# MLP jobs in one block behind the expert tiles, and expert outputs read plainly one group ahead

## The diff under test

The eight MLP jobs follow directly on the 23 tiles, so there are 31 positions instead of 40. For groups 2 to 7 all steps are set at fixed distances ahead of their MLP job, and groups 0 and 1 have steps inside the tiles. The first outputs are read plainly, into a new buffer `y1`, and VectorE adds both. GpSimd's instructions follow no steps any more: the second outputs of group g+1 are issued before the root of group g, the first outputs behind it, with the MLP root of group g-1 between the second and the third of those. The loads of the context and of the MLP weights move from ahead of the tiles to behind the first loads of tiles 7 and 8, and the folding of key and value weights (`FOLDS`) and the preparation of MLP weights start later.

```diff
-    MLP_AT = (24, 26, 28, 31, 33, 35, 36, 39)
-    JOBS = [("tile", j) for j in range(TILES)] + [None] * (MLP_AT[-1] + 1 - TILES)
-    for g, p in enumerate(MLP_AT):
-        JOBS[p] = ("mlp", g)
+    JOBS = [("tile", j) for j in range(TILES)] + [("mlp", g) for g in range(GROUPS)]
...
-    GATHER_EVERY, GATHERED = 9, 8
-    FIRST_PREPARED, LORA = 11, {(13, 1): 0, (17, 0): 1}
+    ATTENTION = {0: (72, 74, 77, 79, 83, 85), 1: (80, 82, 83, 86, 88, 89)}
+    LATER = (-12, -10, -10, -9, -8, -7)
+    MLP_NORM, MLP_TURN = -5, 1
+    FIRST_PREPARED, LORA = 12, {(14, 1): 0, (18, 0): 1}
...
-    FOLDS = {s: i for i, s in enumerate([*range(15, 52, 3), 59, 62, 65])}
+    FOLDS = {s: i for i, s in enumerate([*range(22, 56, 3), 62, 65, 68, 77])}
...
-            self.gather[g] = max(stored, self.gather[g - 1] + self.GATHER_EVERY) if g else stored
-            self.stat[g] = self.gather[g] + self.GATHERED
...
+            first = FCH * self.AT["mlp", g]
+            steps = self.ATTENTION.get(g, [first + n for n in self.LATER])
+            self.stat[g], self.norm[g], self.turn[g], self.scores[g], self.prob[g], self.out[g] = steps
+            self.mlp_norm[g] = first + self.MLP_NORM
...
                             dve.wait_ge(y_first[g], 16 * GB)
+                            own(nc.vector.tensor_tensor(x[:, batches(g), :], x[:, batches(g), :], y1[g % 2][:, :, :], ALU.add))
                             dve.wait_ge(y_second[g], 16 * GB)
...
-                            nc.gpsimd.indirect_dma_start(x[:, g * GB + b, :], None, ys_dram[:, :], rows, compute_op=ALU.add)\
+                            nc.gpsimd.indirect_dma_start(y1[g % 2][:, b, :], None, ys_dram[:, :], rows)\
                               .then_inc(y_first[g], 16)
...
-                    for s in range(PLAN.POSITIONS):
-                        for g in PLAN.groups(PLAN.out, s):
-                            root(g, m_mv, m_veps, m_rstd, m_var, m_root)
-                        for g in PLAN.groups(PLAN.stat, s):
-                            root(g, a_mv, a_veps, a_rstd, a_var, a_root)
-                        for g in range(GROUPS):
-                            if PLAN.gather[g] <= s < PLAN.gather[g] + GB:
-                                for i in range(2):
-                                    k = 2 * (s - PLAN.gather[g]) + i
-                                    gather(g, k // GB, k % GB)
+                    gather_second(0)
+                    for b in range(GB):
+                        gather(0, 0, b)
+                    for g in range(GROUPS):
+                        ahead = g + 1 < GROUPS
+                        if ahead:
+                            gather_second(g + 1)
+                        attention_root(g)
+                        for b in range(GB):
+                            if b == GB // 2 and g:
+                                mlp_root(g - 1)
+                            if ahead:
+                                gather(g + 1, 0, b)
+                    mlp_root(GROUPS - 1)
...
+                            if n + BUFS == EARLY:
+                                sp.dma_start(ctx_one[0:CDIM, :, :], d["ctxT"].rearrange("c (b t) -> c b t", b=BATCH)).then_inc(ctx_back, 16)
...
+                            if n + BUFS == EARLY + 1:
+                                sp.dma_start(quant[:, 0, :], d["w_fcT"]).then_inc(quant_in, 16)
```

More of the change, by code:

```diff
@@ L105 @@
 class Plan:
-    MLP_AT = (24, 26, 28, 31, 33, 35, 36, 39)
-    JOBS = [("tile", j) for j in range(TILES)] + [None] * (MLP_AT[-1] + 1 - TILES)
-    for g, p in enumerate(MLP_AT):
-        JOBS[p] = ("mlp", g)
+    JOBS = [("tile", j) for j in range(TILES)] + [("mlp", g) for g in range(GROUPS)]
     AT = {job: p for p, job in enumerate(JOBS) if job}
     POSITIONS = FCH * len(JOBS)
-    GATHER_EVERY, GATHERED = 9, 8
-    FIRST_PREPARED, LORA = 11, {(13, 1): 0, (17, 0): 1}
+    ATTENTION = {0: (72, 74, 77, 79, 83, 85), 1: (80, 82, 83, 86, 88, 89)}
+    LATER = (-12, -10, -10, -9, -8, -7)
+    MLP_NORM, MLP_TURN = -5, 1
+    FIRST_PREPARED, LORA = 12, {(14, 1): 0, (18, 0): 1}
     RANK, POS, TOTAL, OPENED, START, LIES, ROWS, TABLE = 0, 1, 5, 6, 9, 10, 13, 14
-    FOLDS = {s: i for i, s in enumerate([*range(15, 52, 3), 59, 62, 65])}
+    FOLDS = {s: i for i, s in enumerate([*range(22, 56, 3), 62, 65, 68, 77])}
     def __init__(self):
-        self.gather, self.stat, self.norm, self.turn, self.scores, self.prob, self.out, self.mlp_norm = ({} for _ in range(8))
+        self.stat, self.norm, self.turn, self.scores, self.prob, self.out, self.mlp_norm = ({} for _ in range(7))
         for g in range(GROUPS):
-            stored = FCH * (self.AT["tile", tiles_before(g) - 1] + 1) + 4
-            self.gather[g] = max(stored, self.gather[g - 1] + self.GATHER_EVERY) if g else stored
-            self.stat[g] = self.gather[g] + self.GATHERED
[L125 to L135, removed]
+            first = FCH * self.AT["mlp", g]
+            steps = self.ATTENTION.get(g, [first + n for n in self.LATER])
+            self.stat[g], self.norm[g], self.turn[g], self.scores[g], self.prob[g], self.out[g] = steps
+            self.mlp_norm[g] = first + self.MLP_NORM
     def job(self, p):
@@ L150, in turns @@
     def turns(self, s):
-        kind, n = self.job(s // FCH + 2) if s % FCH == 2 else (None, None)
+        p, c = divmod(s, FCH)
+        kind, n = self.job(p + 2) if c == 2 else self.job(p + self.MLP_TURN) if c == 0 else (None, None)
+        if kind != {2: "tile", 0: "mlp"}.get(c):
+            kind = None
         return [(kind, n)] * (kind is not None) + [("attention", g) for g in range(GROUPS) if self.turn[g] == s]
@@ L1337, in rest @@
             yo = [sb(f"yo{i}", [P, GB, DIM]) for i in range(2)]
-            y2 = [sb(f"y_second{i}", [P, GB, DIM]) for i in range(2)]
+            y1, y2 = ([sb(f"{n}{i}", [P, GB, DIM]) for i in range(2)] for n in ("y_top", "y_second"))
             b_fc, b_row = sb("b_fc", [P, FCH]), sb("b_row", [1, GTOK])
@@ L1399, in _, with turn @@
                     turned_last, out_last = [], []
-                    def turn(kind, n, p):
+                    def turn(kind, n):
                         if turned_last:
@@ L1483, in lora @@
                             pe.wait_ge(small_in, 16 * len(smalls))
-                            pe.wait_ge(t_val_out, 5)
+                            pe.wait_ge(t_val_out, 4)
                             nc.tensor.matmul(att_ps[:, :], a_fc[:, :], bT_fc[:, :], start=True, stop=True).then_inc(lora_mm, 1)
@@ L1487, in lora @@
                             pe.wait_ge(lora_used, 1)
-                            pe.wait_ge(t_val_out, GROUPS)
+                            pe.wait_ge(t_val_out, GROUPS - 1)
                             for c in range(FCH):
@@ L1503, in fold @@
                             pe.wait_ge(t_val_out, i - GROUPS)
-                        if i == GROUPS + 5:
+                        if i == GROUPS + 4:
                             pe.wait_ge(lora_used, 1)
+                        if i == GROUPS + 7:
+                            pe.wait_ge(lora_used, 2)
                         if i < GROUPS:
@@ L1516, in _ @@
                     route_logits()
-                    turn("tile", 0, 0)
-                    turn("tile", 1, 1)
+                    turn("tile", 0)
+                    turn("tile", 1)
                     for s in range(AHEAD):
@@ L1527, in _ @@
                         for kind, n in PLAN.turns(s):
-                            turn(kind, n, p + 2)
+                            turn(kind, n)
                         if s == PLAN.RANK:
@@ L1542, in _ @@
                         for g in PLAN.groups(PLAN.scores, s):
-                            pe.wait_ge(lora_used, 2)
+                            pe.wait_ge(t_val_out, GROUPS)
                             pe.wait_ge(a_xT, g + 1)
@@ L1624, in _ @@
                         for kind, n in PLAN.turns(s):
-                            turned(kind, n, p + 2)
+                            turned(kind, n, PLAN.AT.get((kind, n)))
                         for g in PLAN.groups(PLAN.scores, s):
@@ L1748, in _ @@
                         for g in PLAN.groups(PLAN.mlp_norm, s):
-                            if g < GROUPS - 1:
-                                normalise_mlp(g)
+                            normalise_mlp(g)
                         split(s + AHEAD)
@@ L1791, in _ @@
                                                     AX.X, ALU.max, negate=True).then_inc(a_max, 1)
-                        if s == PLAN.mlp_norm[GROUPS - 1]:
-                            normalise_mlp(GROUPS - 1)
                         for g in PLAN.groups(PLAN.prob, s):
@@ L1807, in own, with stored_and_free @@
                         pool.wait_ge(p_own2, taken.next(p_own2))
-                    def gather(g, n, b):
-                        if n == 0 and b == 0:
-                            for i in range(2):
-                                pool.wait_ge(y_stored[i], 16 * ((tiles_before(g) + 1 - i) // 2))
-                            if g > 1:
```

(41 more changed lines are left out.)

## The computation

```python
x = x + tanh(g_xattn[0]) * attention16(layernorm(x), ctx)       # 16 heads, LoRA, image tokens
x = x + tanh(g_ffn[0])   * moe(layernorm(x))                    # 8 experts, top 2
x = x + tanh(g_xattn[1]) * attention1(layernorm(x), ctx)        # one head: scores, softmax, values
x = x + tanh(g_ffn[1])   * mlp(layernorm(x))                    # 128 -> 512 -> 128, gelu

def moe(x):                       # two experts per token, each 128 -> 512 -> 128 with gelu
    out = einsum('eth,te->th', y, combine)
```

## The kernel as it stood

| what | value |
|---|---|
| time, median of 3 runs | 882.81 us (878.34 to 887.95) |
| the profiled execution: its time, its span | 884.07 us, 882.1 us |
| TensorE busy, whole span | 778.1 us (88%) |
| VectorE, ScalarE, GpSimd busy | 629.4, 526.9, 405.4 us |
| TensorE busy, 600 to 697 us | 97.00 of 97.00 us, clock 0.99 |
| TensorE busy, 697 to 745 us | 35.35 of 48 us, clock 0.94 |
| TensorE busy, 745 to 800 us | 38.55 of 55 us, clock 0.87 |
| TensorE busy, 840 to 882 us | 32.21 of 42 us, clock 0.88 |
| start of VectorE's add of the second outputs, groups 0 to 7 | 697.45, 719.73, 740.77, 759.72, 778.84, 798.66, 822.53, 841.21 us |

### Its profile

One profiled execution on the slowest core, in us unless ns is written; L12 is line 12 of the kernel. 1 busy time (PEld: TensorE's weight loads), 2 busy tenths in 40 slices (PEclk: granted clock), 3 DMA queues, 4 the chain that ended last, 5 costly groups with the idle time before them and its releaser, 6 DMA issues. The chain is left out here.

```text
span 882.1 us, 14037 instructions
## 1 busy us (share of the span) xinstructions
PE 778.1 (88%) x4417; PEld 644.5 (73%) x4417; DVE 629.4 (71%) x1902; ACT 526.9 (60%) x952; POOL 405.4 (46%) x638
## 2 busy tenths in 40 slices
PE   4979999999999999999999984988999977766786
PEld 4769888888888789788888873766888755554554
DVE  3778989889889888898888873864677875433432
ACT  0746676666666667666666653765777675354341
POOL 0025446657566557565666471400001556666510
PEclk8979999999999999999999996998999998996789
DMA  7623014224233233243331106976666732222101
GB/s 177 182 58 113 28 52 128 82 62 142 77 108 104 72 123 93 55 140 86 104 101 42 51 24 250 254 217 217 215 200 211 219 104 64 43 42 43 32 17 36
DMA packets 47456, 96.26 MB, mean 109 GB/s; under 512 B 13828, under 2 KB 29767, under 8 KB 42471
## 3 DMA queue, kind: packets, MB, share of 16 engines
q1 hardware_dynamic: 39511, 86.88, 33.0%
q0 software_dynamic: 7680, 8.43, 4.3%
q10 hardware_dynamic: 192, 0.06, 0.0%
HBM read 73.51 MB, written 46.52 MB: 136 GB/s over the span
## 5 line engine op out<-in xcount | busy, mean ns | idle before, releaser
L1184 POOL TENSOR_TENSOR prob<-expd,inv 128x464 f32<-128x464 f32 (+1 forms) x256 | 144.8, 585 | 171.3 <-DVE inv L1077 160.1
L913 PEld LDWEIGHTS acc<-vals,probT 120*128 120x128 f32 x1024 | 134.4, 192 | 7.4 <-issue 0.9
L913 PE MATMUL acc<-vals,probT 120*128 120x128 f32 x1024 | 135.4, 275 | 0.7 <-issue 0.7
L985 ACT ACTIVATE vals<-val_ps 116x512 f32<-116x512 f32 x128 | 76.4, 597 | 83.9 <-PE val_ps L861 83.8
L1067 DVE TENSOR_TENSOR keys_lo<-key_ps,keys_hi 128x464 fp32r<-128x464 f32 x123 | 78.1, 635 | 39.2 <-ACT keys_hi L1008 34.1
L1014 ACT ACTIVATE expd<-shifted 128x480 f32<-128x480 f32 x128 | 77.0, 602 | 34.5 <-DVE shifted L1087 34.5
L1087 DVE TENSOR_TENSOR shifted<-score_ps,top 128x464 f32<-128x464 f32 (+1 forms) x256 | 92.5, 403 | 4.3
L868 PE MATMUL probT_ps<-ident,prob 128*120 128x128 f32 x512 | 79.9, 278 | 17.4 <-POOL prob L1184 15.9
L1083 DVE TENSOR_REDUCE top<-score_ps 128x4 f32<-128x464 f32 (+1 forms) x256 | 87.7, 384 | 6.8 <-PE score_ps L861 6.5
L980 ACT ACTIVATE probT<-probT_ps 120x512 f32<-120x512 f32 x128 | 76.3, 596 | 26.9 <-PE probT_ps L868 26.5
L1074 DVE TENSOR_REDUCE total<-expd 128x4 f32<-128x464 f32 (+1 forms) x256 | 89.8, 392 | 3.3 <-ACT expd L1014 2.0
(11 more groups left out here) (325 smaller groups left out, 1768.5 us busy)
## 6 DMA issues: line engine op xcount, KB each, us to landing
w<-expert_rows SPq DMA_DIRECT2D x23, 1026.5 KB, 5.3
slot_outputs<-in_x SPq DMA_DIRECT2D x96, 211.0 KB
expert_rows<-expert_split SPq DMA_DIRECT2D x16, 512.0 KB, 3.7
xs<-slot_rows SPq DMA_DIRECT2D x23, 258.0 KB, 3.4
slot_outputs<-yo SPq DMA_DIRECT2D x23, 256.0 KB, 2.0
slot_rows<-in_x SPq DMA_DIRECT2D x15, 258.0 KB, 3.3
vals<-vipa_scratch SPq DMA_DIRECT2D x128, 8.0 KB
expert_in<-in_w1T SPq DMA_DIRECT2D x8, 256.0 KB, 2.8
```

The lines of the kernel that those rows point to most:

```text
L913: mm = nc.tensor.matmul(acc[:, b * DIM:(b + 1) * DIM], probT[:, h * TOK:(h + 1) * TOK], vals[s % 2][:, h * DIM:(h + 1) * DIM], start=(s == ...
L985: nc.scalar.activation(vals[u % 2][0:ORG, :], val_ps[0:ORG, :], ACT.Copy).then_inc(vals_ready, 1)
L1184: op = nc.gpsimd.tensor_tensor(out, part, bcast(inv[:, u % 2, seg, :], n), ALU.mult)
```

## Timing with the edit

The edit saved 0.67% of the run time.

The changed kernel takes 876.93 us (median of 7 runs, 873.77 to 879.17) against 882.46 us before (median of 7): ratio 0.9933, 95% interval 0.9905 to 0.9961. It is faster, by 0.7%: 5.5 us where about 31 were forecast. The profiled execution has a span of 874.2 us (before 882.1).

A forecast was written before the change was run, and what follows sets the result against it. It took the kernel from 697 us on as bound by a loop, not an engine: third add about 738, five groups of 14 us to 808, then 14 us, three of 9 and 3.5, about 852 us (834 to 870).

The forecast's parts named there:

- The loop: Reading loop over groups: one turn of 19.2 us becomes 14 us, so five groups put the last add at 808, not 841.
- TensorE's 11.5 us of work and 2 us of waiting: In one group's turn: MLP, bias, attention and turns take 11.5 us at full clock, waiting for exponentials some 2 us.
- The tail: Behind the last add: one MLP job with attention 14 us, three without 9 us each, add and store 3.5 us.
- The first add at 697.5 stays where it is: Group 0's add: unmoved at 697.5 us, since TensorE is full before it and its work is only reordered.
- The moved context loads change little: Context loads moved by the change: claimed to change little, with no size in us given.
- The third add comes at about 738: Group 2's add: about 738 us (740.8 before), set by tiles and the in-order wait for the first MLP root.
- The danger named: GpSimd's MLP root wait between two reads couples groups again: turn near 19 us, TensorE at low clock, 884 us; no separate chance.

## Looking back

### Why the prediction was wrong

The forecast was 852 us, and 876.93 were measured. The main cause of what was measured: with the reads of a group done one group ahead, and the groups' steps closer together, the stretch from the third group's add to the last one's became 27.0 us shorter, as reads, landing and root left the path; and 19.0 us of that were lost ahead of the third add. There the first group's add came 7.75 us later, mainly behind a load that the change had moved onto the path, and the third 11.2 us later still behind the first, since work on groups 0 and 1 stood in VectorE's order ahead of what TensorE needed for the last tiles.

The forecast was a sum of four stretches of the span:

| stretch, us | forecast | measured | with both losses mended |
|---|---|---|---|
| start to the add of group 0 | 697.5 | 705.2 | 693.2 |
| to the add of group 2 | 40.5 | 54.5 | 49.4 |
| to the add of group 7 | 70 | 73.4 | 73.4 |
| to the end | 44.5 | 41.1 | 41.1 |
| sum | 852.5 | 874.2 | 857.1 |

The time of an execution is 2.0 us above its span, which the forecast left out.

- **The loop.** The forecast said that a turn from group to group, 19.2 us before, would become one of 14: close, with 14.7 in the mean, 73.4 us for five turns against 100.4. It was built from TensorE's 11.5 us of work and 2 us of waiting. TensorE was busy for 33.28 of 40 us at full clock, so an estimate from that is 11.8 us of work and 2.4 idle in a turn of 14.2, and the two terms hold. What the sum left out is that this turn is one chain through TensorE, ScalarE with its two table loads, and VectorE, 14.21 us long. With the reads left as ones that add, but still one group ahead, five turns took 76.9 us, so plain reads give 3.5 of the 27. How the other 23.5 are shared between reading ahead and the closer steps no run shows; before the change GpSimd's reads were on the path in all five turns but the last. GpSimd's order doesn't matter to the turn: with the MLP roots behind all reads the kernel took 876.19 us.
- **The tail.** It was said to be one job of 14 us, three of 9 and 3.5 for the store, 44.5 in all; 41.1 were measured, and 40.9 before the change. That this cancels the 3.4 us by which the loop was put too short is luck.
- **The first step that failed:** "The first add at 697.5 stays where it is, since TensorE is full before it and its work is only reordered", with "The moved context loads change little". The add came at 705.2, and TensorE was busy for 91.47 of the 97 us ahead of 697, not for all. It had been full only because its inputs were there. The first matmul that folds the key weights into the context now waited 5.53 us for a 15 KB row that had been issued behind a 1,440 KB load, 13 us ahead of the fold; before the change it was issued 35 us ahead (544.03 and 579.41). With the loads alone put back ahead of the tiles the kernel took 868.07 us, 8.9 less, and the stretch from the turn of tile 7 to the first add took 100.1 us instead of 106.1. So the load is shown for 6.0 of the 7.75 us. The rest is that this stretch took 98.4 us before the change.
- **The second step that failed:** "The third add comes at about 738", 40.5 us behind the first, since tiles and the wait for the first MLP root would set it. It came 54.5 us behind. The forecast left out that VectorE works in order, and that a group's adds, statistics, its wait for the root and its normalising stand ahead of the splits that feed TensorE. TensorE waited 18.4 us in this stretch for over half a microsecond at a time; before the change it was 10.6. Two waits make most of it, 5.03 and 6.11 us. With groups 0 and 1 normalised one step later, and group 1 turned one step later, the kernel took 869.85 us, 7.1 less, and the third add came 48.3 us behind the first. The first of the two had a second cause: GpSimd began this root 3.7 us late, behind twelve reads just issued; with the root ahead of the last four the kernel took 871.97 us.
- **The danger named,** that GpSimd's wait for an MLP root between two reads would couple the groups again, was not it: taking that wait out from between the reads changed nothing (876.19 us).

With both losses mended (loads ahead, normalising later) the kernel took 860.89 us, inside the range that was forecast (834 to 870). Of the 24.9 us between forecast and result these 16.0 are shown. The other 9 aren't settled by a run. The largest part by the table is again the second stretch, 8.9 us above the forecast even then: it was put at 40.5 us, where before the change it was 43.3, and TensorE is busy there for 35.1 us and idle for 14.2. That the first add came at 693.2, ahead of the forecast, is luck of this execution: its second part began 4.8 us earlier than in the trace before the change.

### What to carry to other kernels

Taking a long landing out of a loop pays in full only from where the loop runs by itself; look also at the stretch in which it is filled, where its steps share in-order engines with older work. A load that is moved later has to be followed to the first instruction that waits for it, with what is queued ahead of it, and not judged by its own size; and it is worth a look whether that instruction reads it at all. Work that an in-order engine does for a later stage, and its waits for it, are best put a step further from what feeds the busiest engine: here one step was worth 7 us.

### What the runs showed of the hardware

In all six kernels that issue twelve reads in a row ahead of group 0's attention root, that root began 8.5 to 9.4 us behind the end of the last read, though its statistics were done 3.7 to 7.6 us earlier. The 7.6 are from the kernel with adding reads, where the statistics came early and the root kept its distance from the reads, 8.8 us. The kernel before issued eight there, and its root began 6.9 us behind the last of them, at once behind its statistics; in the changed kernel with eight reads ahead of the root it came 10.0 us behind the last and was not late either. The profile has no releaser for this time and calls it issue. In later groups, with roots between the reads, it doesn't show: at 808.15 us a root begins within 0.1 us of the end of a read. So GpSimd's next computation can be late behind a run of indirect reads although none of them is waited for. Whether their number or their rate does it stays open.
